# Column tiles of the gated convolution inside the mixing stage, and the last items' gate products inside the gated convolution

## The chip, the cores and the metric

The kernel runs on all eight cores of one Trainium2 chip. The batch of 16 images is split, two images a core, and every core runs the same program without talking to the others. The metric is the device time of the slowest core in microseconds.

## The reference

Four layers are computed one after the other on x of shape (16, 32, 32, 96), in float32: a focal modulation block, a gated convolution block, a four-direction selective scan, and a shifted-window attention block. The change lies in the first two:

```python
# layer 0, end of the focal modulation
x1 = x + (q * (ctx_all @ h_w + h_b)) @ proj_w + proj_b
m  = layer_norm(x1)
x2 = x1 + gelu(m @ fc1_w + fc1_b) @ fc2_w + fc2_b
# layer 1, gated convolution: hidden = 256, the last 96 of the value half are convolved
y = layer_norm(x2)
g, i, c = split(y @ fc1_w.T + fc1_b, (256, 160, 96))
c = instance_norm(depthwise(c, fixed 3x3)) * c      # + 0.5 ahead of the norm
c = depthwise(c, conv_w 7x7) + conv_b
x3 = x2 + (gelu(g) * concat(i, c)) @ fc2_w.T + fc2_b
```

## The kernel before

The program is a row of phases. Each is a block with one instruction stream per engine, ordered by semaphores, and all engines meet at its end.

**Mixing stage** (`focal_mix_and_gate`). Each image is cut in two halves of 512 tokens, which gives four items (0 to 3). `pipeline` runs steps v = 0 to 7, and each item goes through four lags: A (context product, projection, first norm), B (MLP: transposes, three fc1 products, fc2), C (gate norm, its transposes, then yT and yw on ScalarE, and four gate products `g_fc1`, two of them with Gelu between) and D (product of the gates with g2 into h_ps, added to x). So step 5 has B of item 3, C of item 2, D of item 1; step 6 has C of item 3 and D of item 2; step 7 has D of item 3 alone. yT holds one item's normed tokens by channel; yw holds all of them, by column of the image and with zero columns at its sides, for the convolution. `keep_warm` issues products whose result nobody reads.

**Gated convolution** (`gated_convs`). First 16 column tiles (`TILES` is 8 for each of two images): TensorE multiplies three neighbouring columns of yw by g1c, four image columns to a tile (L237), into a ring of four banks; ScalarE copies the even tiles and VectorE the odd ones into cin (L809). Then `filters` (L849) makes the fixed 3x3 filter of three banks, ScalarE adds 0.5 (L893), VectorE sums (L913), TensorE pools the sums over rows (L855), VectorE centres, ScalarE squares, TensorE pools again, VectorE and ScalarE make the inverse deviation, VectorE gates and both engines spread the result over shifted rows (L804). TensorE convolves bank by bank (L253), VectorE adds the bias (L946), SP stores each bank and loads it by channel (L822, L825), VectorE multiplies it into the gates (L952), TensorE makes the rest of fc2 (L183), VectorE adds it, TensorE transposes for the scan (L161). Each engine executes its stream in order, so a wait in it holds everything behind.

The weights g1 and g2 are loaded by SP in the phase before the mixing stage, as part of `MixTiles.load_weights`. In the mixing stage SP loads the two tiles of band matrices for the 7x7 convolution (1.5 MB each) and the tiles of `GateTiles`. After the gated convolution comes the phase of the selective scan and the window attention, which no edit touches.

```python
for m in at(D):                                    # TensorE, L588 on
    for n in range(2):
        pe.wait_ge(z_done[n], m.made())
    pe.wait_ge(qm_done, m.made(D - A))
    wait_earlier(pe, x3_done, m.n)
    to_tiles(h_ps, [...]).then_inc(g2_done, 1)
```

Of the kernel before, what the change touches and what calls it, by code (L numbers as in the profile page):

```python
# [9 lines left out]
F32 = mybir.dt.float32  # L10
# [19 lines left out]
SHIFTS, SLOTS = 3, 4  # L30
WL = W + 4
# [491 lines left out]
class MixTiles:  # L523


    def __init__(self, nc, ctx):
# [5 lines left out]
        self.g1, self.g2 = sb("g1", [C, 2 * GHID]), sb("g2", [P, 2, C])  # L532
# [3 lines left out]
    def load_weights(self, sp, d):  # L536
        for dst, src in ((self.hw, "h_w"), (self.pw[0:C], "proj_w"), (self.pw[C:C + 1], "proj_b"), (self.w1, "fc1_w"), (self.g1, "g1_w")):
# [3 lines left out]
        for dst, src in ((self.w2, "fc2_w"), (self.g2, "g2_w")):  # L541
            sp.dma_start(dst[:, :, :], d[src].rearrange("(n p) c -> p n c", p=P)).then_inc(self.w_loaded, 16)


def focal_mix_and_gate(nc, d, k, x, q, gg, yw, tw, tw_loaded, mt, gt):


    with nc.cleanup_on_exit(), ExitStack() as ctx:
        ph = Phase(nc, "c", ctx)
        hw, pw, w1, w2, g1, g2, mix = mt.hw, mt.pw, mt.w1, mt.w2, mt.g1, mt.g2, mt.mix  # L550
        mT, yT = ph.sb("mT", [C, 2, HALF]), ph.sb("yT", [C, 2, HALF])
# [15 lines left out]
        A, B_, C_, D = 1, 2, 3, 4  # L567
        image, half = lambda m: m.n // 2, lambda m: m.n % 2
# [3 lines left out]
        as_tokens = lambda product: product[:, 0:TILES * C].rearrange("p (j c) -> p j c", c=C)  # L572

        with nc.Block() as block:
            @block.sync
            def _(sp):
                load_bands(sp, tw, [d[f"tw1_{n}"] for n in range(len(tw))], tw_loaded)
                gt.load(sp, d)

            @block.tensor  # L580
            def _(pe):
# [8 lines left out]
                def g_fc1(m, n):  # L590
                    rows = slice(C if n == 3 else 0, P)
                    nc.tensor.matmul(g_ps[n][rows, :], g1[:, n * P + rows.start:(n + 1) * P], yT[:, m.buf(2)], start=True, stop=True).then_inc(g1_done[n], 1)
# [8 lines left out]
                def step(at):  # L601
# [19 lines left out]
                    for m in at(D):  # L621
                        for n in range(2):
                            pe.wait_ge(z_done[n], m.made())
                        pe.wait_ge(qm_done, m.made(D - A))
                        wait_earlier(pe, x3_done, m.n)
                        to_tiles(h_ps, [(lambda j: gg[:, image(m), 0, tile(m, j)], g2[:, 0, :]),
                                        (lambda j: gg[C:P, image(m), 1, tile(m, j)], g2[C:P, 1, :])]).then_inc(g2_done, 1)
# [3 lines left out]
                    for m in at(C_):  # L631
                        pe.wait_ge(gate_norm.normed, m.made())
# [7 lines left out]
                    for m in at(C_):  # L640
                        pe.wait_ge(yT_ready, m.made())
# [7 lines left out]
                pe.wait_ge(mt.w_loaded, 16 * 9)  # L649
                pe.wait_ge(mt.loaded, 16 * BANKS)  # L650
                pipeline(pe, step, ITEMS, D)

            @block.vector
            def _(dve):
# [4 lines left out]
                def gate(m, n, rows):  # L659
                    dve.wait_ge(g1_done[2 + n], m.made())  # L660
                    dve.wait_ge(ggelu_done[n], m.made())
                    gates = gg[rows, image(m), n, cols(m)]
                    nc.vector.scalar_tensor_tensor(gates, g_ps[2 + n][rows, :], k.col("g1b", 2 + n, rows.start, P), gates, ALU.add,
                                                   ALU.mult).then_inc(z_done[n], 1)

                def step(at):
# [10 lines left out]
                    for m in at(D):  # L677
                        dve.wait_ge(x2_biased, m.made())
                        residual(m, g2_done, x3_done, h_ps)
# [7 lines left out]
                    for m in at(C_):  # L687
                        gate(m, 0, slice(0, P))
                    for m in at(C_):
                        gate(m, 1, slice(C, P))  # L690
                pipeline(dve, step, ITEMS, D)

            @block.gpsimd
            def _(pool):
# [12 lines left out]
                pool.wait_ge(mt.w_loaded, 16 * 9)  # L707
                pipeline(pool, step, ITEMS, D)

            @block.scalar  # L710
            def _(act):
# [9 lines left out]

                def step(at):
# [9 lines left out]
                    for m in at(C_):  # L732
                        norm = dict(bias=k.col("gb", 0, 0, C), scale=k.col("gw", 0, 0, C))
                        act.wait_ge(y_turned, m.made())
                        m.wait_freed(act, g1_done[3], 2)
                        nc.scalar.activation(yT[:, m.buf(2)], turn_ps[0:C, :], ACT.Identity, **norm).then_inc(yT_ready, 1)
                        rows = slice(half(m) * H // 2, (half(m) + 1) * H // 2)
                        nc.scalar.activation(yw[0:C, image(m), 1:W + 1, rows], turn_ps[0:C, :].rearrange("c (h w) -> c w h", w=W),
                                             ACT.Identity, **norm).then_inc(yw_ready, 1)
# [4 lines left out]
                pipeline(act, step, ITEMS, D)  # L744


class GateTiles:


    def __init__(self, nc, ctx):  # L750
# [5 lines left out]
        self.loaded = nc.alloc_semaphore("gate_loaded")  # L756
# [8 lines left out]
def gated_convs(nc, d, k, x, gg, yT, gt, tw, tw_loaded, sc):  # L765


    with nc.cleanup_on_exit(), ExitStack() as ctx:  # L768
        ph = Phase(nc, "d", ctx)
        g1c, ltw, blk, convb = gt.g1c, gt.ltw, gt.blk, gt.convb  # L770
        mixed, cv = ph.sb("mixed", [P, 2, J, C]), ph.sb("cv", [C, H, B, W])
        sqrt_warm, std = ph.sb("sqrt_warm", [P, 1]), ph.sb("std", [P, NG, B])
        cin, lev = ph.sb("cin", [SHIFTS * H, C, B, W]), ph.sb("lev", [P, C, B, WL])
# [7 lines left out]
        (mean_ps, var_ps), conv_ps, ring = in_ps, lt_ps, in_ps + lt_ps[1:]  # L781
# [1533 lines left out]
```

## Time and profile before

| | us |
|---|---|
| median of three runs | 749.11 |
| lowest and highest of them | 731.82, 749.15 |
| profiled execution, device time | 735.9 |
| its slowest core (7), first to last instruction | 733.8 |
| spans of the eight cores | 720.8 to 733.8 |
| mean granted clock of TensorE, core 7 | 0.867 of full speed |

The span is the time from the first to the last instruction of one core. All rows below are of core 7 of the profiled execution; times in them are microseconds from its start. PE is TensorE's matmul, PEld its weight load, DVE is VectorE, ACT ScalarE, POOL GpSimd, SPq SyncE's queue of DMA issues. A float32 product shows as two matmul records. In the timeline the bracket tells how long the engine was idle before an instruction and what released it.

### The profile page before, as it was taken

The numbers are of one execution on the slowest core, as the hardware profiler recorded it, in microseconds if no ns is written. First come the engines' busy times: TensorE is split into PE (matmuls) and PEld (weight loads), VectorE is DVE, ScalarE is ACT, GpSimd is POOL, SyncE is SP. The second block draws the span as 40 slices with busy tenths as digits, with TensorE's granted clock in tenths as the row PEclk, the third lists the DMA queues.
The fourth block names the chain that finished last, engine by engine and source line by source line (L and its number), as shares of the span: only waits on it lengthen the run. The fifth ranks groups of instructions, "written<-read, shape, count | busy, mean of one in ns | idle before, by whom it ended". The sixth has DMA issues, their size and how long they took to land.

```text
span 733.8 us, 10361 instructions; the slowest of 8 cores (720.8 to 733.8 us)
## 1 busy us (share of the span) xinstructions
PE 574.7 (78%) x4052; PEld 308.4 (42%) x4052; DVE 524.2 (71%) x765; ACT 322.1 (44%) x427; POOL 359.4 (49%) x193
## 2 busy tenths in 40 slices
PE   0866638999873687898988978698985988898795
PEld 0555525665553652232332322233341334566564
DVE  3439923632149515999999999999999998776512
ACT  0329301332138136535773853663942834444331
POOL 4015122321000005699999999699997953221001
PEclk9985557998595869999999999899996899979969
DMA  7920071000010304982232985001020100000000
GB/s 152 238 60 6 16 201 31 1 1 0 24 33 2 88 0 141 234 205 55 86 93 68 220 195 148 29 29 59 29 58 29 26 0 2 1 2 12 13 1 21
DMA packets 28561, 47.88 MB, mean 65 GB/s; under 512 B 18185, under 2 KB 19330, under 8 KB 27586
## 3 DMA queue, kind: packets, MB, share of 16 engines
q1 hardware_dynamic: 28514, 47.23, 25.2%
q8 instruction: 32, 0.52, 0.3%
q14 instruction: 15, 0.12, 0.1%
HBM read 42.20 MB, written 5.01 MB: 64 GB/s over the span
## 4 chain that ended last, share of the span: by engine, by line
DVE 29%; issue 19%; PE 11%; ACT 4%; POOL 0%; DVEq 0%; ACTq 0%
DVE s_banks L1463 12%; DVE s_state L1474 10%; PE s_banks L1825 2%; PE s_banks L1242 1%; PE s_banks L1819 1%; PE s_banks L1280 1%; DVE w_bias L1631 1%; DVE w_peak L1969 1%; DVE s_c_rep L1965 1%; PE s_banks L1753 1%; DVE s_c_rep L1971 1%; ACT s_c_rep L1926 1%; PE s_banks L1733 1%; DVE w_w_n_part L133 1%; ACT s_decay L1362 1%
## 5 line engine op out<-in xcount | busy, mean ns | idle before, releaser
L1548 POOL TENSOR_TENSOR s_state<-s_state,s_c_rep 128x1024 f32<-128x1024 f32 x95 | 222.3, 2365 | 32.8 <-DVE s_state L1474 32.7
L1280 PE MATMUL s_banks<-s_state,ident 128*128 128x512 f32 x384 | 191.2, 630 | 0.9 <-POOL s_state L1548 0.9
L1474 DVE TENSOR_TENSOR_SCAN s_state<-s_decay,s_banks 128x1024 f32<-128x1024 f32 x75 | 171.5, 2287 | 2.8 <-ACT s_decay L1362 0.3
L1280 PEld LDWEIGHTS s_banks<-s_state,ident 128*128 128x128 f32 x384 | 74.7, 200 | 106.0 <-issue 81.6
L1362 ACT ACTIVATE s_decay<-s_dt,s_a_neg 128x1024 f32<-128x1024 f32 x75 | 85.3, 1143 | 41.1 <-DVE s_state L1474 40.7
L1463 DVE TENSOR_TENSOR s_banks<-s_dx,s_banks 128x1024 f32<-128x1024 f32 x75 | 90.7, 1209 | 6.9 <-PE s_banks L1231 5.0
L1237 PE MATMUL s_banks<-s_rows,s_sel 96*128 96x512 bf16 x138 | 44.4, 405 | 41.8 <-DVE s_state L1474 41.8
L1362 ACT ACTIVATE s_banks<-s_dt,s_a_neg 128x1024 f32<-128x1024 f32 x21 | 23.5, 1119 | 86.0 <-DVE s_state L1474 86.0
L1237 PEld LDWEIGHTS s_banks<-s_rows,s_sel 96*128 96x128 bf16 x138 | 11.7, 101 | 94.7 <-DVE s_state L1474 71.2
L1536 POOL TENSOR_TENSOR s_b_rep<-s_dx,s_b_rep 128x1024 f32<-128x1024 f32 x21 | 49.6, 2362 | 0.0
L1474 DVE TENSOR_TENSOR_SCAN s_state<-s_banks,s_b_rep 128x1024 f32<-128x1024 f32 x21 | 47.6, 2266 | 0.0
L145 POOL TENSOR_TENSOR w_w_n_rstd<-w_w_n_var,minus_half 128x4 f32<-128x4 f32 x12 | 12.2, 1013 | 69.4 <-DVE w_w_n_var L140 69.3
L1521 POOL TENSOR_TENSOR s_left<-s_rest,s_part 128x1024 f32<-128x1024 f32 x2 | 4.3, 2138 | 81.4 <-ACT s_part L1362 81.4
L416 DVE COPY b_lev<-b_gel 32x512 f32<-32x512 f32 x51 | 30.4, 596 | 10.4 <-ACT b_gel L473 9.6
L1427 ACT ACTIVATE scan_y<-s_plain 32x1024 f32<-32x1024 f32 x20 | 30.6, 1530 | 0.4
L253 PE MATMUL b_ps<-b_lev,tw_chunk 96*32 96x64 f32 (+1 forms) x768 | 21.7, 309 | 9.4 <-DVE b_lev L416 5.6
L145 POOL TENSOR_TENSOR c_c_n_rstd<-c_c_n_var,minus_half 128x4 f32<-128x4 f32 x8 | 8.1, 1018 | 41.4 <-DVE c_c_n_var L140 41.4
L1242 PE MATMUL s_banks<-scan_xT,scan_wc 96*32 96x512 f32 x96 | 23.2, 858 | 2.0 <-PEq L768 2.0
L253 PEld LDWEIGHTS b_ps<-b_lev,tw_chunk 96*32 96x32 f32 (+1 forms) x768 | 20.2, 171 | 10.6 <-issue 6.0
L1242 PE MATMUL s_banks<-scan_xT,ident 96*32 96x512 f32 x96 | 23.6, 826 | 0.0
L416 ACT COPY b_lev<-b_gel 32x512 f32<-32x512 f32 x33 | 20.7, 627 | 0.5
L2000 DVE TENSOR_TENSOR xw<-xw,s_banks 128x384 f32<-128x384 f32 x8 | 4.4, 552 | 22.7 <-PE s_banks L1825 20.2
(229 smaller groups left out, 952.7 us busy)
## 6 DMA issues: line engine op xcount, KB each, us to landing
s_c_rep<-scratch_rows SPq DMA_DIRECT2D x120, 128.0 KB, 4.7
s_b_rep<-scratch_rows SPq DMA_DIRECT2D x84, 128.0 KB, 2.7
tw_chunk<-in_tw SPq DMA_DIRECT2D x5, 1152.0 KB, 19.6
tw_chunk<-in_tw SPq DMA_DIRECT2D x2, 1536.0 KB, 27.5
scratch_parts<-s_part SPq DMA_DIRECT2D x2, 768.0 KB, 4.0
scratch_rows<-s_rest SPq DMA_DIRECT2D x2, 512.0 KB, 3.1
x<-in_x SPq DMA_DIRECT2D x2, 384.0 KB, 4.3
scratch_mix<-b_acc SPq DMA_DIRECT2D x3, 256.0 KB, 2.7
```

The source lines that it names most:

```text
L145: self.nc.gpsimd.tensor_tensor(self.rstd[:, u], self.var[:, u], self.minus_half[:, 0:self.tiles], ALU.pow).then_inc(self.rstdd, 1)
L253: last = nc.tensor.matmul(out[c * H:(c + 1) * H, g * B * W:(g + 1) * B * W], tile[:, ch, :], src[0:rows, ch, :, n * step:n * step + W], st ...
L416: last = copy(*spread_copy(lev[level + 1], gel[level], bank, c, s, FOCAL[level + 1][0] // 2))
L1237: return nc.tensor.matmul(out, sel[:, n % GROUP, :], rows[:, m, g, half(h)], start=True, stop=True)
L1242: last = nc.tensor.matmul(out[quadrant(o), :], weights(o), scan_half(xT[:, m], o, h), start=True, stop=True)
L1280: last = nc.tensor.matmul(ysum[:, half(h)], k.ident[:, :], state[:, t % RING, half(h)], start=(n == 0), stop=(n == NS - 1))
L1362: return nc.scalar.activation(dst, src, *a, **kw)
L1427: nc.scalar.activation(y[quadrant(o), v % DB, :].rearrange("p (r w) -> p r w", w=W), scan_view(sc.plain[quadrant(o), 0], o), ACT.Copy).the ...
L1463: nc.vector.tensor_tensor(inputs[t % 2][:, :], dx[:, u % 2, :], inputs[t % 2][:, :], ALU.mult).then_inc(multiplied, 1)
L1474: nc.vector.tensor_tensor_scan(state[:, t % RING, :], factor, term, 0.0, ALU.mult, ALU.add).then_inc(scanned, 1)
L1536: nc.gpsimd.tensor_tensor(product, dx[:, t // NS % 2, :], product, ALU.mult).then_inc(pool_multiplied, 1)
L1548: nc.gpsimd.tensor_tensor(state[:, t % RING, :], state[:, t % RING, :], c_rep[:, n, :], ALU.mult).then_inc(weighted, 1)
```

## The change

- **Column tiles move.** The ring, the products and the copies into cin go to the C lag of the last item (step 6) in the mixing stage. TensorE makes four tiles, item 3's transposes, four tiles, then eight. Their ring is the banks of the projection, fc1 and fc2. cin is allocated outside the phases. ScalarE and VectorE copy as before, even and odd tiles. ScalarE writes yw ahead of yT for item 3.
- **Late products move.** The D lag of items 2 and 3 and the four gate products of item 3 with their Gelus and gate values are left out of the mixing stage, whose pipeline ends at step 6. They are issued in the gated convolution: gate products 0 and 1 behind the filters, 2 behind the first pooling, 3 after the variance, item 2's fc2 after the first gated bank, item 3's fc2 behind the last convolution; VectorE makes the gate values and the first residual between the second and third bank's bias, the second residual ahead of the wait for the third bank's load.
- **Weights move.** g1, g2 and yT belong to `GateTiles`; g1 and g2 are loaded by SP at the start of the mixing stage, ahead of the bands, and TensorE waits for them before its first product.
- **Pooling bank.** The second pooling writes the second half of the first one's bank.
- **Warming products** ahead of the last product are 12 instead of 24.

```diff
 # focal_mix_and_gate, SyncE
+                gt.load_mlp(sp, d)
                 load_bands(sp, tw, [d[f"tw1_{n}"] for n in range(len(tw))], tw_loaded)
                 gt.load(sp, d)
 # TensorE
+                def columns_in(first, past):
+                    for n in range(first, past):
+                        wait_earlier(pe, column_out[n % 2], (n - len(ring)) // 2 + 1)
+                        column_tile(nc, ring[n % len(ring)], yw, gt.g1c, n).then_inc(column_done, 1)
...
                     for m in at(D):
+                        if m.n < LAST - 1:
+                            for n in range(2):
+                                pe.wait_ge(z_done[n], m.made())
+                            pe.wait_ge(qm_done, m.made(D - A))
+                            wait_earlier(pe, x3_done, m.n)
+                            gate_fc2(nc, gt, gg, h_ps, m.n).then_inc(g2_done, 1)
...
                     for m in at(C_):
+                        if m.n == LAST:
+                            pe.wait_ge(gt.loaded, 16 * 5)
+                            pe.wait_ge(yw_ready, 2)
+                            pe.wait_ge(x1_done, ITEMS)
+                            pe.wait_ge(x2_done, ITEMS)
+                            columns_in(0, len(ring))
                         pe.wait_ge(gate_norm.normed, m.made())
                         pe.wait_ge(mT_ready, m.made(1))
                         turn(gate_norm.cen[:, m.buf(2)], y_turned)
...
                     for m in at(C_):
+                        if m.n == LAST:
+                            columns_in(len(ring), COLUMN_TILES)
+                            pe.wait_ge(yw_ready, ITEMS)
+                            columns_in(COLUMN_TILES, columns)
+                            continue
                         pe.wait_ge(yT_ready, m.made())
...
-                pe.wait_ge(mt.w_loaded, 16 * 9)
+                pe.wait_ge(mt.w_loaded, 16 * 7)
                 pe.wait_ge(mt.loaded, 16 * BANKS)
-                pipeline(pe, step, ITEMS, D)
+                pe.wait_ge(gt.mlp_loaded, 32)
+                pipeline(pe, step, ITEMS, C_)
 # VectorE, C lag
+                        if m.n == LAST:
+                            for n in range(1, columns, 2):
+                                dve.wait_ge(column_done, n + 1)
+                                column_copy(nc.vector.tensor_copy, cin, ring[n % len(ring)], n).then_inc(column_out[1], 1)
+                            continue
 # ScalarE, C lag
+                        if m.n == LAST:
+                            columns_out(0, len(ring))
+                            act.wait_ge(y_turned, m.made())
+                            to_yw(m, norm)
+                            columns_out(len(ring), COLUMN_TILES)
+                            to_yT(m, norm)
+                            columns_out(COLUMN_TILES, columns)
+                            continue
 # gated_convs
-        (mean_ps, var_ps), conv_ps, ring = in_ps, lt_ps, in_ps + lt_ps[1:]
+        mean_ps, var_ps, conv_ps = in_ps[0], in_ps[0][:, HALF // 2:HALF], lt_ps
+        late_ps, late_fc2_ps = (in_ps[1], lt_ps[0], in_ps[1], in_ps[0]), same_ps[0:2]
 # TensorE
-                pe.wait_ge(gt.loaded, 16 * 5)
-                for n in range(B * TILES):
...
                 for bank in range(BANKS):
                     filters(bank)
+                last_fc1(0)
+                pe.wait_ge(lt_ready, 1)
+                last_fc1(1)
                 pool_over_rows(summed, s1, mean_ps, pooled)
+                pe.wait_ge(late_gelu, 1)
+                last_fc1(2)
                 pool_over_rows(ssqd, s2, var_ps, ssq_pooled)
+                pe.wait_ge(vard, 1)
+                last_fc1(3)
+                pe.wait_ge(gated, 1)
+                gate_fc2(nc, gt, gg, late_fc2_ps[0], LAST - 1).then_inc(late_fc2, 1)
+                pe.wait_ge(late_gelu, 2)
                 for bank in range(BANKS):
                     convolve(bank)
...
                 last.then_inc(joined, 1)
+                pe.wait_ge(late_z, 2)
+                gate_fc2(nc, gt, gg, late_fc2_ps[1], LAST).then_inc(late_fc2, 1)
                 keep_warm(nc, in_ps[0], k.ident, WAIT_WARM)
                 for m in range(B):
                     pe.wait_ge(z_done, BANKS + m)
+                    pe.wait_ge(late_x, 2 * m)
 # ScalarE, behind the three adds of 0.5
+                for n in range(2):
+                    act.wait_ge(late_fc1, n + 1)
+                    nc.scalar.activation(gg[:, image_of(LAST), n, cols_of(LAST)], late_ps[n][:, :], ACT.Gelu,
+                                         bias=k.col("g1b", n)).then_inc(late_gelu, 1)
 # VectorE
+                for bank in range(BANKS):
+                    convolved(bank)
+                    if bank == BANKS - 2:
+                        last_gate(0, slice(0, P))
+                        last_gate(1, slice(C, P))
+                        late_residual(0)
                 for bank in range(BANKS - 1):
                     dve.wait_ge(cv_loaded[bank], 16)
                     gate_input(bank, slice(0, B))
+                late_residual(1)
                 dve.wait_ge(cv_loaded[BANKS - 1], 16)
...
-WAIT_WARM = 24
+WAIT_WARM = 12
```

The new functions hold the moved operations; `column_tile` is the loop of four `shifted_product` calls of before and `gate_fc2` the pairs of products of `to_tiles`, two for each of four token tiles:

```python
def gate_fc1(nc, gt, yT, bank, n):
    rows = slice(C if n == 3 else 0, P)
    return nc.tensor.matmul(bank[rows, :], gt.g1[:, n * P + rows.start:(n + 1) * P], yT, start=True, stop=True)

def load_mlp(self, sp, d):
    sp.dma_start(self.g1[:, :], d["g1_w"]).then_inc(self.mlp_loaded, 16)
    sp.dma_start(self.g2[:, :, :], d["g2_w"].rearrange("(n p) c -> p n c", p=P)).then_inc(self.mlp_loaded, 16)
```

## Rows read from the trace of the kernel before

**Rows 1.** The page, the chain that ended last, shares by line
```profile
DVE s_banks L1463 12%; DVE s_state L1474 10%; PE s_banks L1825 2%; PE s_banks L1242 1%; PE s_banks L1819 1%; PE s_banks L1280 1%; DVE w_bias L1631 1%; DVE w_peak L1969 1%; DVE s_c_rep L1965 1%; PE s_banks L1753 1%; DVE s_c_rep L1971 1%; ACT s_c_rep L1926 1%; PE s_banks L1733 1%; DVE w_w_n_part L133 1%; ACT s_decay L1362 1%
```

**Rows 2.** Timeline, mixing stage: start us, length us, engine, line, operation, [idle before]
```profile
159.76 0.64 PE L584 MATMUL c_turn<-ident,c_c_n_cen 128*96 128x128 f32 x4
...
173.93 1.05 PE L592 MATMUL c_g_b<-c_yT,mix_g 96*32 96x512 f32 x2
...
175.81 1.05 DVE L153 TENSOR_SCALAR c_c_n_cen<-x,c_c_n_moments,c_c_n_rstd 128x96 f32<-128x96 f32 x4
...
175.88 4.10 PE L598 MATMUL c_h<-mix_g,gg 128*128 128x96 f32 x16 [0.90 <-issue]
...
181.03 0.77 ACT L736 ACTIVATE c_yT<-c_turn,cols 96x512 f32<-96x512 f32 x1 [7.35 <-PE c_turn L584]
...
187.28 1.92 PE L592 MATMUL c_g_b<-c_yT,mix_g 96*32 96x512 f32 x2
...
189.23 0.76 DVE L663 SCALAR_TENSOR_TENSOR gg<-c_g_b,cols,gg 32x512 f32<-32x512 f32 x1 [1.10 <-PE c_g_b L592]
...
190.09 5.40 PE L598 MATMUL c_h<-mix_g,gg 128*128 128x96 f32 x16 [0.90 <-issue]
...
195.59 0.55 DVE L657 TENSOR_TENSOR x<-x,c_h 128x384 f32<-128x384 f32 x1 [5.61 <-PE c_h L598]
...
197.14 5.07 PE L237 MATMUL d_banks<-gate_g1c,yw 97*96 97x96 f32 x33 [1.65 <-PEq L548]
```

**Rows 3.** Timeline, column tiles copied out and first filters
```profile
198.74 0.47 ACT L809 COPY d_cin<-d_banks 96x384 f32<-96x384 f32 x1 [12.37 <-PE d_banks L237]
...
200.02 0.55 DVE L809 COPY d_cin<-d_banks 96x384 f32<-96x384 f32 x1 [3.87 <-PE d_banks L237]
...
209.64 0.47 ACT L809 COPY d_cin<-d_banks 96x384 f32<-96x384 f32 x1 [0.89 <-PE d_banks L237]
...
210.32 0.55 DVE L809 COPY d_cin<-d_banks 96x384 f32<-96x384 f32 x1 [0.81 <-PE d_banks L237]
...
211.02 5.36 PE L849 MATMUL d_banks<-d_cin,gate_ltw 96*32 96x512 f32 x48 [0.74 <-DVE d_cin L809]
```

**Rows 4.** Windows of TensorE: stretch, length, busy (count), granted clock, DMA share, GB/s
```profile
177.00:179.00 2.00, 2.00 (x9) 0.66 0.00 0
...
200.00:202.00 2.00, 2.00 (x17) 0.62 0.66 201
202.00:204.00 2.00, 2.00 (x27) 1.00 0.83 256
```

**Rows 5.** Timeline, statistics of the gated convolution
```profile
217.89 0.42 PE L855 MATMUL d_banks<-d_s,gate_blk 128*128 128x48 f32 x2 [1.52 <-DVE d_s L913]
```

**Rows 6.** Timeline, spread, convolutions and what follows them
```profile
225.95 15.31 ACT L804 COPY d_lev<-d_cm 32x512 f32<-32x512 f32 x24 [2.69 <-DVE d_cm L941]
...
231.13 3.64 PE L253 MATMUL d_banks<-d_lev,tw_chunk 128*32 128x64 f32 x128 [8.39 <-issue]
...
243.45 0.69 DVE L946 TENSOR_TENSOR d_out<-d_banks,gate_convb 128x512 f32<-128x512 f32 x1 [2.84 <-PE d_banks L253]
...
244.18 5.62 PE L197 MATMUL d_banks<-ident 128*128 128x128 f32 x48
...
253.23 2.35 DVE L952 TENSOR_TENSOR gg<-gg,d_cv 32x1024 f32<-32x1024 f32 x2 [0.99 <-DMA d_cv<-scratch_mix]
...
254.50 7.14 PE L183 MATMUL d_banks<-gate_w,gg 96*128 96x96 f32 x32 [4.70 <-DVE gg L952]
```

**Rows 7.** Timeline and DMA issues by kind, start of the mixing stage
```profile
100.09 0.83 SPq L232 DMA_DIRECT2D tw_chunk<-in_tw  x2
...
104.43 1.99 PE L604 MATMUL c_h<-mix_sum,mix_hw 96*96 96x512 f32 x2 [10.25 <-DMA mix_sum<-scratch_mix]
...
tw_chunk<-in_tw SPq DMA_DIRECT2D x2, 1536.0 KB, 27.5
...
mix_sum<-scratch_mix SPq DMA_DIRECT2D x3, 256.0 KB, 5.4
```

More of the change, by code:

```diff
@@ L30 @@
 SHIFTS, SLOTS = 3, 4
+ITEMS, TILES = 2 * B, J // 2
 WL = W + 4
@@ L567, in focal_mix_and_gate @@
         A, B_, C_, D = 1, 2, 3, 4
+        ring, columns = (proj_ps, fc1_a, fc1_b, fc2_ps), B * COLUMN_TILES
+        column_done, column_out = ph.sem("column_done"), ph.pair("column_out")
         image, half = lambda m: m.n // 2, lambda m: m.n % 2
@@ L720, in gate_gelu, with columns_out, to_yT, to_yw @@
                     nc.scalar.activation(gg[:, image(m), n, cols(m)], g_ps[n][:, :], ACT.Gelu, bias=k.col("g1b", n)).then_inc(ggelu_done[n], 1)
+                def columns_out(first, past):
+                    for n in range(first, past, 2):
+                        act.wait_ge(column_done, n + 1)
+                        column_copy(nc.scalar.copy, cin, ring[n % len(ring)], n).then_inc(column_out[0], 1)
+                def to_yT(m, norm):
+                    m.wait_freed(act, g1_done[3], 2)
+                    nc.scalar.activation(yT[:, m.buf(2)], turn_ps[0:C, :], ACT.Identity, **norm).then_inc(yT_ready, 1)
+                def to_yw(m, norm):
+                    rows = slice(half(m) * H // 2, (half(m) + 1) * H // 2)
+                    nc.scalar.activation(yw[0:C, image(m), 1:W + 1, rows], turn_ps[0:C, :].rearrange("c (h w) -> c w h", w=W),
+                                         ACT.Identity, **norm).then_inc(yw_ready, 1)
                 def step(at):
@@ L743, in _, with image_of, cols_of, tokens_in @@
                 act.wait_ge(pads, 2)
-                pipeline(act, step, ITEMS, D)
+                pipeline(act, step, ITEMS, C_)
+LAST = ITEMS - 1
+def image_of(n):
+    return n // 2
+def cols_of(n):
+    return slice(n % 2 * HALF, (n % 2 + 1) * HALF)
+def tokens_in(x, n):
+    return x[:, image_of(n), n % 2 * TILES:(n % 2 + 1) * TILES]
+def as_tokens(product):
+    return product[:, 0:TILES * C].rearrange("p (j c) -> p j c", c=C)
+def gate_fc1(nc, gt, yT, bank, n):
+    rows = slice(C if n == 3 else 0, P)
+    return nc.tensor.matmul(bank[rows, :], gt.g1[:, n * P + rows.start:(n + 1) * P], yT, start=True, stop=True)
+def gate_fc2(nc, gt, gg, bank, item):
+    for j in range(TILES):
+        at = slice(cols_of(item).start + j * P, cols_of(item).start + (j + 1) * P)
+        nc.tensor.matmul(bank[:, j * C:(j + 1) * C], gg[:, image_of(item), 0, at], gt.g2[:, 0, :], start=True, stop=False)
+        last = nc.tensor.matmul(bank[:, j * C:(j + 1) * C], gg[C:P, image_of(item), 1, at], gt.g2[C:P, 1, :], start=False, stop=True)
+    return last
+def gate_values(nc, k, gg, item, n, bank, rows):
+    values = gg[rows, image_of(item), n, cols_of(item)]
+    return nc.vector.scalar_tensor_tensor(values, bank[rows, :], k.col("g1b", 2 + n, rows.start, P), values, ALU.add, ALU.mult)
+def column_tile(nc, bank, yw, g1c, n):
+    for w in range(SLOTS):
+        last = shifted_product(nc, bank[0:SHIFTS * H, w * C:(w + 1) * C], yw, n // COLUMN_TILES, n % COLUMN_TILES * SLOTS + w, g1c[:, :])
+    return last
+def column_copy(copy, cin, bank, n):
+    b, at = n // COLUMN_TILES, n % COLUMN_TILES * SLOTS
+    return copy(cin[:, :, b, at:at + SLOTS], shifted_columns(bank))
+COLUMN_TILES = W // SLOTS
 class GateTiles:
@@ L886, in _ @@
             def _(act):
-                for n in range(0, B * TILES, 2):
-                    act.wait_ge(c_summed, n + 1)
-                    columns_out(nc.scalar.copy, n)
                 act.wait_ge(cleared, 2)
@@ L966, in _ @@
                 variance()
-                for stage in (gate, convolved):
-                    for bank in range(BANKS):
-                        stage(bank)
+                for bank in range(BANKS):
+                    gate(bank)
+                for bank in range(BANKS):
+                    convolved(bank)
[3 more added lines that the diff above has]
+                        late_residual(0)
                 for bank in range(BANKS - 1):
```

89 lines of the change are left out of this document (35 added, 54 removed).

## The prediction, made before the changed kernel was run

> **What bounds the kernel now.** I read the page first. The chain that ended last [rows 1] is led by the scan's VectorE lines (L1463, L1474). The change touches nothing of the scan, so it can only start it earlier. What matters is therefore whether every engine is held up by the same thing at the places the change touches, and I read the timeline of the mixing stage's end, of the column tiles and of the gated convolution, and then the clock and the transfers.
>
> In [rows 2] the reader is to see a pipeline that empties. After the third item's last gate product (start 173.93, end 174.98) TensorE has work from two items only. It multiplies item 2's gates by g2 (175.88, 4.10 us), turns item 3, waits for ScalarE's yT (181.03), makes four gate products one by one with Gelu between (the last at 187.28), waits for VectorE's product (189.23), multiplies again (190.09, 5.40 us), and VectorE adds the result at 195.59. The granted clock falls in this stretch to half speed, 1.2 GHz [rows 4]. Then the phase ends, and 1.00 us later (196.14 to 197.14) the column tiles begin, alone on TensorE. [rows 3] show them: at 1.2 GHz one tile per 1.28 us (198.74 to 200.02), at 2.4 GHz one per 0.68 us (209.64 to 210.32), and the filters start at 211.02. The evacuations take 0.47 and 0.55 us, each engine has every second tile, so TensorE sets this pace.
>
> **What is removed from the path.** The stretch from 174.98 to 211.02 is 36.04 us long. In the changed kernel its TensorE work is: four column tiles, item 3's transposes, twelve column tiles, a phase change. Nothing else: the fc2 of items 2 and 3 and the four gate products of item 3 go to the gated convolution.
> - Tiles: 16 by 0.68 = 10.88 us. I take the full-clock row, since TensorE comes from a stretch at the full clock and is not let idle. If all run at 1.2 GHz it is 16 by 1.28 = 20.48, 9.6 more.
> - Transposes: 0.64 (159.76 [rows 2]).
> - The last VectorE copy: the tile of 210.32 started its copy 0.7 before the filters (211.02), of it 0.55 is the copy: 0.6.
> - Phase change: 1.00.
>
> Sum 13.1 us, so the filters start at 174.98 + 13.1 = 188.1 instead of 211.02: 22.9 us are gained.
>
> Can anything make TensorE wait between the tiles? The first four need items 0 to 2 in yw and four free banks; item 3's norm sum is long done. VectorE still scales item 3 until 176.86 (175.81, 1.05), takes tile 1 then, and tile 5, the first to need that bank again, comes near 179. The transposes need the same 176.86 and come after four tiles, at 177.7. ScalarE takes tiles 0 and 2, then the write of yw (0.77), then tile 4; the last eight tiles need yw and begin four tiles (2.7 us) after the transposes. So none waits; a delay of ScalarE is covered by about 1.7 us, and beyond that each us costs one.
>
> **What is added to the gated convolution.** Six pieces, in the order of the queues.
> - Gate products 0 and 1 on TensorE between the filters and the pooling. The filters end at 216.38 (211.02 + 5.36 [rows 3]); the pooling waited 1.52 us for VectorE's sums [rows 5]. Two products take about 0.9 to 1.05 each (173.93 [rows 2]), 1.9 together: 0.4 us late. Below: nothing. Above: at 1.2 GHz 2 by 1.92 (187.28) less 1.52 = 2.3. I take 0.4, as [rows 3] have the filters at the fast pace. Behind the pooling stand centring, squares and everything after.
> - The two Gelus on ScalarE go in front of the squares. A ScalarE operation of this size takes about 0.77 (181.03 [rows 2]); one fits while VectorE sums, the other lies beside pooling and centring, which the squares wait for and which the 0.4 already moved. 0, at most 0.5.
> - Products 2 and 3: TensorE idles 8.39 us before the first convolution [rows 6]; 2 us of it are used. 0.
> - Item 2's fc2 waits for the first bank's gate, near 225.95, where ScalarE's spread copies start; they take 15.31 us for three banks, 5.1 each, so the convolution can't start before 231.1. The fc2 takes 5.40 at the slow clock: it ends at 231.35, 0.2 past it, and the next bank waits for its own 5.1 us of copies anyway. 0.
> - VectorE: two gate values of about 0.76 and a residual of 0.55 (189.23, 195.59) = 2.1 us, in the 2.84 us in which it waited for the last convolution (243.45 [rows 6]). 0; without that gap, the third store and what follows it would come 2.1 late, less what SP's queue is behind by then.
> - Item 3's fc2 (3 to 5.4 us) replaces twelve of the 24 warming products (5.62 us for 24 [rows 6], so 2.8 saved). They stay within the wait for the last columns of the mix at 253.23. The last residual (0.55) goes into the 0.99 us for which VectorE waited there. 0.
>
> The POOL clears of lev's margins had the column tiles as cover; now ScalarE waits for them before it reads the first bank of filters. They start with the phase, beside that bank (a third of 5.36 us, 1.8). 0; each us by which they outlast it would count.
>
> **What is moved to the mixing stage's start.** g1 and g2 (192 and 96 KB) were loaded near 50 us; now SP issues them ahead of the band tiles, at 100.09 [rows 7], and TensorE waits for both before its first product, which before waited for the mix until 104.43. The two issues take 0.83. If they land with the mix: 0. The mix's own 256 KB transfers need 5.4 us: 100.9 + 5.4 = 106.3, 1.9 us late. I take the middle, 1.0, as there are transfers in front but half as many bytes. TensorE is what all others wait for in that stage, so the delay counts in full. The Trainium skill (DMA: Bandwidth & Descriptors, Anatomy of one DMA and Rules for kernel authors) says to issue a load early and wait for it late, since each carries a fixed cost of about 2 us. By that rule this edit speaks against the change; an estimate with the page's 2 us in place of my middle would make the time 1 us longer. No row here isolates that cost.
>
> **The sum.** 22.9 less 0.4 less 1.0 = 21.5 us. The profiled execution took 735.9 us, so 714.4. That execution lies 4.1 above the lowest run shown (731.82) and 13.2 below the median (749.11, with two of three near 749); from the lowest the same sum gives 710.3, from the median 727.6. I predict 713.
>
> **The rivals.**
> 1. *The clock falls in the column tiles.* For: it fell at 177 to 179 [rows 4], just where they will run, and what TensorE did ahead of that is unchanged up to 174.98. Against: it fell while TensorE stood waiting again and again, and the tiles are dense; in [rows 4] it rose in the midst of exactly this work. If it falls and recovers as from 197.14 to 201.5, some 3.5 tiles cost 0.6 more: 716.5. If it stays down for all 16: 724. The Trainium skill (TensorE: Matmul & The Clock Gate, What's actually happening) has a busy TensorE at the full clock and an idle one at half of it, which speaks for my sum; the trace agrees at both ends. Chance 0.17, of it a third for the long case.
> 2. *The late products stand in the way of the statistics*, because the clock is down as the filters end: +1.9 on the pooling and 0.5 on the squares: 716.8. Chance 0.09.
> 3. *More than the sum.* TensorE is busier in the gated convolution, so the clock may stay up over the product and transposes that follow 253.23, work which ran at half speed in this core. The product takes 7.14 us [rows 6], the transposes behind it are half as many; half of both could go: 3.6 + 1.4, up to 5 us, 709.4. Against: the idle time ahead of it is as long as before. Chance 0.12.
> 4. *Slower.* The g1 and g2 loads don't go ahead of the bands but share the transfer engines with them. The bands take 27.5 us to land [rows 7]; if g2 lands with them, TensorE starts at 100.9 + 27.5 = 128.4, not 104.4: 24.0 lost against 22.5 gained, 737.4. It decides from a landing at 127 on. Against: they are issued first, the mix behind which they queue landed in 5.4. Chance 0.02.
> 5. *The change doesn't do what it says*: a ring or an evacuation holds up tiles, or the scan loses what it was given, and some 10 us of the gain stay. I see no row for it. 724, chance 0.04.
>
> **Numbers.** The forecast has 0.56. The range 704 to 728 reaches from the third rival's gain on the lowest run (731.82 - 26.5 = 705.3) to the same sum from the median; inside it lie rivals 1, 2, 3 and 5. About 2% is what a measurement of this kernel can tell from no change: 14.7 us here. The forecast, rivals 2 and 3 and the short case of 1 gain more: 0.88. The long case of 1 and rival 5 gain about 12: 0.10. Slower: 0.02.
>
> **What would show it.** Column tiles directly behind item 2's last gate product, 0.68 us apart, at a granted clock of 1.00; the filters about 36 - 13 = 23 us nearer to that product; the pooling's wait gone and 0.4 us late; no longer idle before the last convolution's sum; the first product of the mixing stage waiting for the g1 and g2 loads, near 105.4; the stretch from the filters to VectorE's last gate input within 1 us of before (211.02 to 253.23: 42.2), and the scan as long as before. Wrong would be: a clock of 0.5 in the tiles, an idle TensorE between them, or a start of mixing past 107.

## The result, and the profile after

The changed kernel is faster. Its executions took 714.80 to 717.91 us, and against the kernel before the ratio is 0.9737, with a 95% interval of 0.9703 to 0.9771. A second set of executions of both gave 0.9731 (0.9696 to 0.9767). The comparison leaves out executions in which one half of the chip ran slower than the other, among them those of the kernel before at 749 us and above and one of the changed kernel at 732.29; all others of the kernel before lie between 731 and 741 us, with their middle near 736. So 2.6% is 19 us of 736.

| | before | after |
|---|---|---|
| profiled execution, us | 735.9 | 714.9 |
| span of its slowest core, us | 733.8 (core 7) | 713.0 (core 3) |
| mean of the eight spans, us | 728.2 | 707.2 |

The page of the changed kernel: the span, its part 1 and the row of the granted clock from part 2. Lines carry new numbers: L238 is L237 of before, L808 the gate products (L592), L815 and L816 the product with g2 (L598), L936 the filters (L849), L942 the pooling (L855), L254 the convolution (L253), L184 the last product (L183), L836 the copies into cin (L809).

```profile
span 713.0 us, 10310 instructions; the slowest of 8 cores (699.7 to 713.0 us)
...
PE 569.2 (80%) x4028; PEld 303.8 (43%) x4028; DVE 523.4 (73%) x765; ACT 322.0 (45%) x427; POOL 359.5 (50%) x193
...
PEclk9995555999967799989999999999996999879969
```

The same part 1 of the kernel before:

```profile
PE 574.7 (78%) x4052; PEld 308.4 (42%) x4052; DVE 524.2 (71%) x765; ACT 322.1 (44%) x427; POOL 359.4 (49%) x193
```

VectorE, ScalarE and GpSimd are as busy as before, and TensorE's busy time fell by 5.5 us; the rest of the 20.8 went out of the gaps. The timeline of core 3, start of the mixing stage (rows that answer to [rows 7]):

```profile
101.67 0.32 SPq L855 DMA_DIRECT2D gate_g<-in_g_w  x1
101.68 1.91 POOL L715 MEMSET yw<- 97x2176 f32 x1 [22.25 <-POOLq L391]
102.04 0.42 SPq L856 DMA_DIRECT2D gate_g<-in_g_w  x1
102.51 0.93 SPq L233 DMA_DIRECT2D tw_chunk<-in_tw  x2
...
107.57 1.99 PE L609 MATMUL c_h<-mix_sum,mix_hw 96*96 96x512 f32 x2 [11.97 <-DMA gate_g<-in_g_w]
```

TensorE's first product waits for the g1 and g2 loads now, as on all eight cores, and here comes 5.9 us after the phase's start (101.68, where GpSimd's first instruction in it stands). The same timeline at the end of the mixing stage (answers to [rows 2, 3]):

```profile
177.00 1.04 PE L808 MATMUL c_g_b<-gate_yT,gate_g 96*32 96x512 f32 x2
...
177.97 0.92 PE L238 MATMUL c_proj<-gate_g1c,yw 97*96 97x96 f32 x8
...
180.77 0.60 PE L585 MATMUL c_turn<-ident,c_c_n_cen 128*96 128x128 f32 x4
...
188.00 0.84 PE L238 MATMUL c_fc_b<-gate_g1c,yw 97*96 97x96 f32 x8
...
188.69 0.84 PE L238 MATMUL c_fc<-gate_g1c,yw 97*96 97x96 f32 x8
...
189.57 0.55 DVE L836 COPY cin<-c_fc 96x384 f32<-96x384 f32 x1 [0.81 <-PE c_fc L238]
...
191.13 5.36 PE L936 MATMUL d_banks<-cin,gate_ltw 96*32 96x512 f32 x48 [1.61 <-PEq L547]
```

From item 2's last gate product (177.00) the tiles run without a gap, one per 0.69 us, and the filters start 14.13 us behind it. In the core of [rows 2, 3] it was 211.02 - 173.93 = 37.09. The timeline of the gated convolution (answers to [rows 5, 6]):

```profile
196.42 1.98 PE L808 MATMUL d_banks<-gate_yT,gate_g 96*128 96x512 f32 x4
...
198.24 0.32 PE L942 MATMUL d_banks<-d_s,gate_blk 128*128 128x48 f32 x2
...
206.20 15.34 ACT L904 COPY d_lev<-d_cm 32x512 f32<-32x512 f32 x24 [2.69 <-DVE d_cm L1045]
...
211.58 3.50 PE L254 MATMUL d_banks<-d_lev,tw_chunk 128*32 128x64 f32 x128
...
216.50 2.04 PE L254 MATMUL d_banks<-d_lev,tw_chunk 128*32 128x64 f32 x128 [1.42 <-issue]
...
221.63 3.59 PE L254 MATMUL d_banks<-d_lev,tw_chunk 128*32 128x64 f32 x128 [3.09 <-issue]
...
225.29 0.69 DVE L1050 TENSOR_TENSOR d_out<-d_banks,gate_convb 128x512 f32<-128x512 f32 x1 [2.40 <-PE d_banks L254]
...
229.59 5.49 PE L198 MATMUL d_banks<-ident 128*128 128x128 f32 x24
...
235.20 2.35 DVE L1056 TENSOR_TENSOR gg<-gg,d_cv 32x1024 f32<-32x1024 f32 x2 [0.60 <-DMA d_cv<-scratch_mix]
...
236.47 4.91 PEld L184 LDWEIGHTS d_banks<-gate_w,gg 96*128 96x128 f32 x32 [1.68 <-DVE gg L1056]
```

The late products behind the filters' pair are in waits, as planned. But the clock has moved: the second convolution runs fast now and the third at half speed (2.04 and 3.59 us; before 3.32 and 2.04 on core 7), and the twelve warming products take 5.49 us where 24 took 5.62.

One core is no measure for the chip, so the starts of the same instructions were read from the timeline of each of the eight cores. Means of the eight, us:

| stretch | before | changed | second profile of it |
|---|---|---|---|
| phase start to first product | 2.98 | 3.97 | 4.64 |
| first product to filters | 104.09 | 82.59 | 82.33 |
| filters to first pooling | 6.87 | 7.74 | 7.96 |
| first pooling to first convolution | 13.24 | 13.31 | 13.28 |
| first convolution to last product (L183, L184) | 23.83 | 24.73 | 24.87 |
| last product to scan | 11.55 | 9.64 | 10.71 |
| scan and windows | 467.08 | 466.50 | 467.72 |

21.5 us are gained in the second stretch, 1.0 to 1.7 lost in the first, 0.9 to 1.1 in the third, 0.9 to 1.0 in the fifth, 0.8 to 1.9 won in the sixth.

### The profile page after: what moved, and what is told of

Its sections match the earlier page's. It is cut to its first block, busy times and chain, and to the rows that moved or that the text cites. A ratio compares the mean times of both kernels' runs of the same rounds, so it can differ in the third digit from the quotient of the medians.

```text
span 713.0 us, 10310 instructions; the slowest of 8 cores (699.7 to 713.0 us)
## 1 busy us (share of the span) xinstructions
PE 569.2 (80%) x4028; PEld 303.8 (43%) x4028; DVE 523.4 (73%) x765; ACT 322.0 (45%) x427; POOL 359.5 (50%) x193
## 4 chain that ended last, share of the span: by engine, by line
DVE 29%; issue 19%; PE 14%; ACT 3%; POOL 0%; DVEq 0%; ACTq 0%
DVE s_banks L1579 12%; DVE s_state L1590 10%; PE s_banks L1396 2%; PE s_banks L1358 2%; PE s_banks L1939 2%; PE s_banks L1933 1%; DVE w_bias L1745 1%; DVE w_peak L2083 1%; DVE s_c_rep L2079 1%; PE s_banks L1867 1%; DVE s_c_rep L2085 1%; ACT s_c_rep L2040 1%; DVE w_w_n_part L134 1%; PE s_banks L1847 1%; PE s_banks L1353 1%
## 5 line engine op out<-in xcount | busy, mean ns | idle before, releaser
L254 PE MATMUL b_ps<-b_lev,tw_chunk 96*32 96x64 f32 (+1 forms) x768 | 21.6, 307 | 11.0 <-DVE b_lev L417 6.7
L254 PEld LDWEIGHTS b_ps<-b_lev,tw_chunk 96*32 96x32 f32 (+1 forms) x768 | 20.0, 170 | 12.4 <-issue 7.7
L417 ACT COPY b_lev<-b_gel 32x512 f32<-32x512 f32 x33 | 20.7, 627 | 0.5
```

The lines of the kernel that those rows point to most:

```text
L254: last = nc.tensor.matmul(out[c * H:(c + 1) * H, g * B * W:(g + 1) * B * W], tile[:, ch, :], src[0:rows, ch, :, n * step:n * step + W], st ...
L417: last = copy(*spread_copy(lev[level + 1], gel[level], bank, c, s, FOCAL[level + 1][0] // 2))
```

## The experiments

Two theories stood against each other. Mine: the gain is work and waiting that left the path, and the losses are the late loads and the clock's falls. The rival: the gain comes mostly from running the column tiles early and at the full clock. Every edit is against the changed kernel. "Core mean" is the mean of the eight spans over the executions compared: in the first set 728.2 before and 707.5 for the changed kernel, in the second set 729.0 and 710.0. The change is thus worth 20.7 us of the core mean in the first set and 19.0 in the second; the first four experiments belong to the first set, the other three to the second. In all of them the warming products stay at 12 where the text says nothing else, and the loads of g1 and g2 stay moved.

### Only the column tiles moved

```diff
-                        if m.n < LAST - 1:
-                            ...
+                        # D lag for all items again, also on VectorE
...
                             columns_in(COLUMN_TILES, columns)
-                            continue
...
-pipeline(pe, step, ITEMS, C_)
+pipeline(pe, step, ITEMS, D)
 # gated_convs: last_fc1, gate_fc2, last_gate, late_residual and the two Gelus left out
```

> The changed kernel with only the column tiles moved: item 2's and item 3's products with g2 and item 3's gate products, Gelus and gate values are back in the mixing stage. Theory: the gain comes from work that left the path. Back on it are item 2's product (3.1 us and 0.9 of waiting), four gate products with their Gelus (4.4 us at the full clock, 7.4 at half), a wait for VectorE (0.8 to 2.6), item 3's product (3.1 to 5.4) and the residual (0.7): 13 to 20 of the 23 us return, ratio 0.985 to 0.995. Rival: the gain is mostly that the column tiles run beside item 3's norm and at the full clock; then more than half of it stays, ratio below 0.98.

Measured: ratio 0.999 (0.9962 to 1.0019), core mean 727.3. Nothing clear of the spread is gained, less than even my theory's range. Timeline of its core 0:

```profile
172.85 1.49 PE L238 MATMUL c_fc_a<-gate_g1c,yw 97*96 97x96 f32 x8
...
174.13 1.49 PE L238 MATMUL c_fc_b<-gate_g1c,yw 97*96 97x96 f32 x8
...
184.13 0.84 PE L238 MATMUL c_fc<-gate_g1c,yw 97*96 97x96 f32 x8
...
184.81 1.05 PE L804 MATMUL c_g_a<-gate_yT,gate_g 96*128 96x512 f32 x2
...
189.64 0.43 PE L811 MATMUL c_h<-gate_g,gg 128*128 128x96 f32 x2 [0.90 <-issue]
...
192.90 0.55 DVE L672 TENSOR_TENSOR x<-x,c_h 128x384 f32<-128x384 f32 x1 [3.36 <-PE c_h L812]
...
194.47 7.85 PE L932 MATMUL d_banks<-cin,gate_ltw 96*32 96x512 f32 x48 [1.68 <-PEq L547]
```

The four gate products, the product with g2 and the residual stand behind the tiles again, 8.6 us of them (184.81 to 193.45) even at the full clock. Here the first tiles ran at half clock (one per 1.28 us), the others at the full one. The means over the cores: first product to filters 96.18, 7.9 less than before; but filters to pooling 9.36 on account of filters that take 7.85 us instead of 5.36, 2.5 more; the first product 1.7 later (4.72); the convolution stretch 0.8 more (24.65); the last product to the scan 0.4 more (11.96). 7.9 less 5.4 leaves 2.5, and 0.9 is seen in the core mean. My theory missed the late loads and the half clock in the filters, so its range was too good for this kernel. The rival falls too: moving the tiles alone brings almost nothing.

### Only the late products moved

```diff
-                            columns_in(0, len(ring))
 # and the other columns_in, columns_out and copies of step 6
 # gated_convs, each engine's stream, ahead of the filters
+                for n in range(columns):
+                    wait_earlier(pe, column_out[n % 2], (n - len(ring)) // 2 + 1)
+                    column_tile(nc, ring[n % len(ring)], yw, gt.g1c, n).then_inc(column_done, 1)
```

> The changed kernel with only the late products moved: the column tiles are at the start of the gated convolution as before. Theory: the mixing stage ends about 5 us after item 2's last gate product (transposes, yT, yw), then a phase change and the tiles, 13.9 us as before: the filters start some 20 us behind that product, 36 before and 14 in the changed kernel, so 16 us of 22 are gained, ratio 0.979 to 0.981. Rival: without the tiles in the mixing stage TensorE idles there, the clock falls, and tiles, filters and late products run at half speed: ratio 0.985 or more.

Measured: ratio 0.9809 (0.9788 to 0.983), core mean 714.2, 14.0 below the kernel before. As expected, within 2 us. Timeline of TensorE on its core 0:

```profile
168.85 1.04 PE L798 MATMUL c_g_b<-gate_yT,gate_g 96*32 96x512 f32 x2
...
172.04 0.61 PE L585 MATMUL c_turn<-ident,c_c_n_cen 128*96 128x128 f32 x4 [2.14 <-DVE c_c_n_cen L154]
...
175.13 13.73 PE L238 MATMUL d_banks<-gate_g1c,yw 97*96 97x96 f32 x128 [2.48 <-PEq L547]
...
189.61 5.36 PE L935 MATMUL d_banks<-cin,gate_ltw 96*32 96x512 f32 x48 [0.74 <-DVE cin L826]
```

From item 2's last gate product to the filters it is 20.76 us here, 20.6 in the mean of the cores, and 14.14 in the changed kernel. The 6.5 us between them are TensorE's waits for item 3's norm and for the end of the phase, and tiles that run at half clock in part (their granted clock is 0.77 to 0.85 on the eight cores). So the tiles bring little by themselves and over 4 us once the late products are out of their way. The two halves give 0.9 and 14.0, both together 20.7 (19.0 in the second set), so 4 to 6 us come only with both. Part of that is a cost that each half pays in full and their sum counts twice: the first product is 1.7 us late in the one and 1.3 in the other (4.26 us after the phase's start here). How the rest divides between filled waits and the clock was not separated.

### The wait for g1 and g2 later

```diff
-                pe.wait_ge(gt.mlp_loaded, 32)
                 pipeline(pe, step, ITEMS, C_)
...
                         pe.wait_ge(yT_ready, m.made())
+                        if m.n == 0:
+                            pe.wait_ge(gt.mlp_loaded, 32)
```

> The changed kernel, with TensorE's wait for g1 and g2 moved from ahead of its first product to ahead of its first gate product, some 35 us later. Theory: in the changed kernel the loads land after the mix and hold TensorE by 1.0 to 1.6 us, so the first product comes 2.4 to 4.3 us after the phase's start as before (changed kernel: 3.1 to 5.9), and the ratio to the kernel before falls from 0.974 to about 0.972. Rival: the mix itself lands later, since all share the transfer engines; then the first product stays where it is and the ratio stays 0.974.

Measured: ratio 0.9739 (0.9683 to 0.9795), too wide for 1 us. The stretch itself is clear: first product 2.85 us after the phase's start in the mean, 2.6 to 3.3 on the cores, where the changed kernel has 3.97 and 4.64. The timeline of its core 4:

```profile
101.29 0.32 SPq L856 DMA_DIRECT2D gate_g<-in_g_w  x1
...
104.64 1.99 PE L609 MATMUL c_h<-mix_sum,mix_hw 96*96 96x512 f32 x2 [9.44 <-DMA mix_sum<-scratch_mix]
```

The mix is the releaser again, on all eight cores, so the late landing of g1 and g2 is shown as the cause, and its price is 1.1 to 1.8 us. The time did not follow: the core mean is 708.1, that of the changed kernel 707.5. In this profile filters to pooling took 8.7 to 8.8 us on six cores, not three or four, and from the scan on the mean is 469.1 us instead of 466.5, most of the excess on cores 4 to 7, whose mean granted clock was 0.849 to 0.858 (0.879 to 0.898 on cores 0 to 3). On cores 4 and 5 it was 0.81 both in the tiles and in the filters.

### Four unread products behind the last tile

```diff
                             columns_in(COLUMN_TILES, columns)
+                            pe.wait_ge(x3_done, LAST - 1)
+                            keep_warm(nc, h_ps, k.ident, 4)
                             continue
```

> The changed kernel with four products that nobody reads (0.5 us at the full clock) behind the last column tile. In the changed kernel filters and pooling take 7.1 us on five cores and 8.8 on three, on which the granted clock is 0.66 there. Theory: the idle time over the phase change (1.6 us, 1.1 with the products) makes the clock fall on those cores; with less of it fewer cores show 8.8, and the mean over the cores falls by up to 0.6 us. Rival: where the fall comes is set by what TensorE did long before, and as many cores show 8.8; no change of the ratio either way.

Measured: filters to pooling 7.11 us on all eight cores; ratio 0.9752 (0.9683 to 0.9821), core mean 708.5. The windows of TensorE show what happens (stretch, length, busy and count, granted clock, DMA share, GB/s); first core 2 of the changed kernel, whose filters start at 184.88:

```profile
183.00:185.00 2.00, 0.39 (x8) 1.00 0.00 0
185.00:187.00 2.00, 2.00 (x16) 0.77 0.20 51
187.00:189.00 2.00, 2.00 (x16) 0.50 0.67 189
189.00:191.00 2.00, 2.00 (x23) 0.88 0.82 264
```

And core 2 of the kernel with the four products, filters from 185.84:

```profile
184.00:186.00 2.00, 1.01 (x12) 1.00 0.00 0
186.00:188.00 2.00, 2.00 (x21) 1.00 0.16 26
188.00:190.00 2.00, 2.00 (x24) 1.00 0.15 26
```

TensorE was idle over the phase change (0.39 of 2 us busy), and the clock fell from 2.4 to 1.2 GHz within the filters, after the tiles had run at 2.4. The third window of the first fence shows half speed for the whole 2 us; over the 7.05 us of these filters the granted clock is 0.76. Five profiles have the tiles directly ahead of the phase change, 1.6 us of idle time there and no products to fill it: in them the clock falls to half within the filters on 23 of 40 cores (the changed kernel 3 and 4 of 8) and stays at 1.00 on 15, and the other two are the cores that were at 0.81 already. With the four products, and 1.0 us of idle time, it falls on 0 of 16. Where the filters follow the tiles within one phase, 0.74 us behind them, as in the kernel before and with only the late products moved, it falls on none of 16 either. The transfers in the third window are not what decides: core 3 of the changed kernel, whose filters start at 191.13, has nearly the same share of them at the full clock:

```profile
193.00:195.00 2.00, 2.00 (x25) 1.00 0.63 171
```

The products cost 0.3 us of phase change, and 0.6 to 0.9 come back ahead of the pooling. The time doesn't show it: the core mean is 708.5 against 707.5.

### Both of them

```diff
+ the two edits above together
```

> The changed kernel with both edits of the first call: the wait for g1 and g2 ahead of the first gate product, and four unread products behind the last column tile. Alone the first made the first product 1.1 us earlier and the second kept filters and pooling at 7.1 us on all eight cores, but neither moved the time by what four executions can tell. Theory: both add up, 1.1 + 0.6 - 0.3 = 1.4 us: core mean 706.1, ratio 0.972. Rival: what is won ahead is given back behind, as the clock's falls only move to other work: core mean 707.5 to 708.

Measured: ratio 0.9714 (0.968 to 0.9748), core mean 705.5 against 710.0 of the changed kernel beside it, 4.5 lower where 1.4 was expected. The stretches account for 1.7 (first product) and 0.9 (pooling) less 0.3 of them; 1.0 more each lie in the mixing stage and ahead of the scan, where no edit acts directly; that they come through the clock is likely and not shown. So the sum was right in sign and too small; how much of the rest would stay in more executions is open, since the time of the slowest core, which the ratio takes, fell by 1.3 us only, and the interval of the ratio overlaps that of the changed kernel (0.9696 to 0.9767).

### Products ahead of the third convolution

```diff
                 for bank in range(BANKS):
+                    if bank == BANKS - 1:
+                        keep_warm(nc, same_ps[1], k.ident, 12)
                     convolve(bank)
```

> The changed kernel with twelve products that nobody reads (2.8 us at the full clock) in TensorE's wait of 3.1 us ahead of the third bank's convolution. In the changed kernel that convolution ran at half clock on all cores (3.6 us, 2.04 before on six of eight), and the stretch from the first convolution to the last product is 24.7 us against 23.8 before. Theory: with the clock kept up the third takes 2.04, the stretch shrinks by 0.7 to 1.0, core mean 706.6. Rival: SyncE's store and load chain sets that stretch; then the convolution is faster and the stretch stays, core mean 707.5; or the products delay the convolution, 708.5.

Measured: ratio 0.977 (0.973 to 0.9809), core mean 711.7, so 1.7 slower in the mean than the changed kernel, though the intervals of the two ratios overlap. Its core 7, TensorE's timeline:

```profile
215.49 2.94 PE L198 MATMUL d_banks<-ident 128*128 128x128 f32 x24
218.66 2.04 PE L254 MATMUL d_banks<-d_lev,tw_chunk 128*32 128x64 f32 x128 [0.23 <-issue]
...
224.59 2.94 PE L198 MATMUL d_banks<-ident 128*128 128x128 f32 x24
...
232.47 7.14 PE L184 MATMUL d_banks<-gate_w,gg 96*128 96x96 f32 x32 [4.94 <-DVE gg L1058]
```

The third convolution takes 2.04 on all cores, and the stretch to the last product is 24.02 instead of 24.87: my theory of that stretch holds. What it did not tell is the next one. The warming products ran at the full clock too, in 2.94 us instead of 5.49, TensorE stood idle for 4.94 us ahead of the last product, and that product ran at half speed on all eight cores, the transposes at a granted clock of 0.50 to 0.67: last product to scan 12.20 instead of 10.71. What was won at the convolution (0.85) was given back behind it (1.5). These two stretches account for 0.6 of the 1.7 us; the rest is not explained.

### 24 warming products instead of 12

```diff
-WAIT_WARM = 12
+WAIT_WARM = 24
```

> The changed kernel with 24 warming products as before, in place of 12. Theory: twelve more take 2.8 to 5.5 us; at the half clock seen there (5.49 for the twelve) the 24 end 4 us after the last columns are there, and the last product starts later: stretch from first convolution to last product 3 to 4 us longer, of which up to 1.5 comes back because product and transposes then run at the full clock: core mean 709 to 710. Rival: the clock is up by then, they fit, and product to scan shrinks from 9.6 to 7.9: core mean 706.

Measured: ratio 0.9705 (0.9667 to 0.9743), core mean 708.0 against 710.0. Neither was right in its sizes. Timeline of its core 2:

```profile
228.43 8.25 PE L198 MATMUL d_banks<-ident 128*128 128x128 f32 x48
236.51 3.71 PE L184 MATMUL d_banks<-gate_w,gg 96*128 96x96 f32 x32
```

The 24 delay the last product by 1.2 us (26.09 in place of 24.87), not by 3 or 4. In return product, transposes and phase change take 7.82 us on every core, 2.9 less than 10.71, where the changed kernel has between 7.9 and 12.5. From the first convolution to the scan it is 33.91 us here, 35.58 in the second profile of the changed kernel and 34.37 in the first. So halving the warming products was a loss of 0.5 to 1.7 us within the change; the core mean is 2.0 lower, and the intervals of the ratios overlap. Kernels that join 24 or 18 of them to the two edits above were not run.

## Why the prediction was right or wrong

**The stretch to the filters: right.** The sum was 13.1 us from the end of item 2's last gate product to the filters. It is 14.13 from that product's start (177.00), which lasts 1.04: 13.09. All eight cores have 14.13 or 14.14. No ring, copy or norm held a tile up, and the tiles ran at the full clock on all cores, so rival 1 did not come. The gain for the core of the rows is 37.09 - 14.14 = 22.95, predicted 22.9. What was missed is that this core was one of the three with the longest stretch before: over the eight it was 34.6 to 37.1, mean 35.94. The gain of the chip is that of a typical core, 21.8.

**g1 and g2: right in kind, small in size.** 1.0 taken, 1.0 and 1.7 measured; the bound of 1.9 held in the means, not on four single cores, which start 5.0 to 6.2 us into the phase (2.98 before in the mean). The rule of the Trainium skill (DMA: Bandwidth & Descriptors, Rules for kernel authors), to issue early and wait late, fits the experiment with the later wait, which took the delay away. Rival 4 needed a landing with the bands; the loads landed by 107.57, 5.5 us after the second was issued.

**The pooling: the term that was mis-sized.** I took 0.4 for two gate products between filters and pooling. Where the clock is up the pair costs 0.24 (7.11 against 6.87). I had written that the filters run at the fast pace; on three cores, in the second profile four, they fell to 1.2 GHz and the stretch is 8.8, 1.9 later. Mean 0.9 to 1.1. Rival 2 thus came true on part of the cores, but through the filters, not through the gate products behind them: the phase change left TensorE idle between two dense stretches. The Trainium skill (TensorE: Matmul & The Clock Gate, What's actually happening) has an idle TensorE at half the clock; I weighed that for the tiles and not for the 1.6 us behind them. In the traces those 1.6 us were followed by the fall on 23 of 40 cores, so they allow it and don't force it.

**What lies behind the pooling: not 0.** Item 2's product, the Gelus, VectorE's late work and the second residual are hidden, as said: VectorE still waited for the third convolution and for the last columns (0.60 us at 235.20), and first pooling to first convolution is 13.24 and 13.31. But the stretch from the first convolution to the last product is 0.9 to 1.0 longer. Products ahead of the third convolution took 0.7 to 0.85 of that away, so it is in the main that convolution's half clock. The kernel before agrees: its one core whose third convolution took 3.64 us has 24.75, the others 23.4 to 24.2. I had charged only time, not the clock of what comes later. It isn't the late work itself: with only the column tiles moved and no late product, the third convolution took 3.27 to 3.44 us on all eight cores, and the stretch was 24.65. What shifts the clock there stays open.

**The last product: rival 3, in part.** With 0.12 I had put up to 5 us on a clock that stays up behind 253.23. It came for 0.8 to 1.9 in the mean; three of eight cores had 7.9, in the second profile one, as before. I had argued against it that the idle time ahead of the product would be as long as before; it was 4.1 us in the mean before and 1.2 and 2.2 behind the change. With 24 warming products none is left, and all eight cores have 7.8.

**The sum** was 21.5, and the spans of the profiled executions differ by 20.8 in the slowest core and 21.0 in the mean; the ratio says 19.4 of 736 (16.9 to 21.9). That the sum comes so near is partly luck. In the means of the cores the stretch to the filters gave 21.8 for 22.9, the loads took 1.0 to 1.7 for 1.0, the pooling 0.9 to 1.1 for 0.4 and the third convolution's stretch 0.9 to 1.0 for 0; the last product, put at 0, gave 0.8 to 1.9 back.

**The base: wrong.** The step that failed is in "The sum": I set the 21.5 against 735.9, and then named 713 with a range drawn from all three runs shown, without deciding whether 749.11 or 735.9 is what the kernel takes. Against the median shown, 713 reads as a gain of 36 us, or 4.8%, which no term of the sum carries, and the ratio times that median gives 729.4, outside my range: its upper end, 728, was the full 21.5 off the median and left nothing for a smaller gain. The profile pointed to the answer: the profiled execution, at 735.9, was within 0.6% of the lowest run. 714.4, the sum on the profiled execution, would have been the number to name; the changed kernel's median is 715.46.

## What to carry to other kernels

At the end of a pipeline, move the last items' dependent work into the waits of the next stage and pull independent dense work forward together: alone the two halves gave 14.0 and 0.9 us, both 19.0 to 20.7. Look at TensorE's idle time over each phase change and ahead of each short product, since what a product costs behind it depends on the clock. Warming products that ended 4.3 us ahead of the last product in the mean left it at half clock on all eight cores, and those that reached up to it kept it at the full one. Where a profile's own time is far from the median shown, settle which one the forecast is made on before giving a number.

## What the runs showed of the hardware that was not expected

Making one stretch of TensorE faster made the next slower: with the third convolution at 2.04 us, where most cores had 3.5 to 3.6, its stretch won 0.85 us. Behind it TensorE was idle for 4.3 us in the mean ahead of the last product, which ran at 1.2 GHz on all eight cores, and that stretch lost 1.5. Half a microsecond of unread products, with the idle time over the phase change down from 1.6 to 1.0 us, kept the clock at 2.4 GHz through the filters on 16 of 16 cores; without them it fell to 1.2 GHz on 23 of 40.
